# Eight transformer blocks' short attentions: the order of raw copy, raw transposes and output copies

## The chip, the cores and the metric

One Trainium2 chip, eight cores. Each core runs the same program on its own rotated copy of one batch's tokens and writes its own 256 tokens; the cores exchange nothing. The metric is device time in microseconds of the slowest core.

## The reference

Four layers follow each other on x of shape (2, 1024, 256), with 16 heads of width 16: layer 0 has self attention, cross attention to 154 context tokens and a GELU MLP; layer 1 has attention in windows of 128 tokens, a cross attention that keeps the 16 best scores of each row, and a SwiGLU MLP; layer 2 is a cross attention; layer 3 has self attention, cross attention and an MLP. Cut to what matters here:

```
scores = einsum('bqhd,bkhd->bhqk', q, k) * hd ** -0.5      # cross: k, v of the context; window: q, k, v of 128 tokens
attn   = softmax(scores, axis=-1)
out    = einsum('bhqk,bkhd->bqhd', attn, v).reshape(B, N, D)
x      = x + (out @ w + b)                                  # with gates in some layers
```

## The kernel before

The work alternates between token stages (projections, norms, MLPs) and attention stages 0 to 6: self, cross, window, topk, cross, self on the own tokens, cross on the own tokens. An attention stage goes over units p: four heads times 512 queries (256 in stages 5 and 6), eight units in stages 1, 2 and 4, four in stage 6. Each engine runs its instructions in the order written by hand in its own function; semaphores hold them where they need each other. There is no planner.

The change touches the attentions that are neither self nor topk, called short: cross (stages 1, 4 and 6) and window (stage 2). A unit there has these steps:

- `max_tile(p+2, k)` on TensorE (L1334 cross, L1338 window): score tiles for the row maxima of the unit after next, into two alternating PSUM banks; `reduce_tile` on VectorE (L1886, L1889) takes the maxima. There are M = 8 such tiles in a wide cross unit and 4 in a window unit, split into quarters `tiles[0]` to `tiles[3]`; the last two units have none. `parts(p+2)` (L1904, L1907) on VectorE splits the maxima into two bfloat16 parts.
- `turn_max(p+1)` on TensorE (L1349) transposes the parts; `rows(p+1)` on ScalarE (L1729) copies them, and a DMA puts them as rows into the stack of queries of unit p+1.
- `exp_step(p, e)`: scores on TensorE (L1378 and L1381 cross, L1373 window), exponentials on ScalarE (L1747). E is 3 in a wide cross unit, 2 in window and in stage 6. Two slots of PSUM are in turn.
- `outputs(p-1, ...)` on TensorE (L1441 cross, L1423 window): probabilities times values, into one bank, `PS_OUT`.
- `raw(p-1)` on ScalarE (L1698): copies that bank to `o_raw` in SBUF. It waits for all values of unit p-1 and for the raw transposes of p-2, and is awaited by the first values of the next unit.
- `turn_raw(p-2)` on TensorE (L1575): transposes `o_raw` into the bank `PS_MISC`. It waits for `raw(p-2)` and, through `o_ready`, for `final(p-3)`.
- `normalise(p-2)` on VectorE (L1856, L1858): reads `PS_MISC`, reciprocal of the sums, product to `o_norm`.
- `turn_norm(p-2)` on TensorE (L1583): transposes `o_norm` back into `PS_MISC`.
- `final(p-2)` on ScalarE (L1709, two instructions): reads `PS_MISC`, adds the bias of the values, writes `o_t`, the input of the next projection.

`o_raw`, `o_norm`, `PS_OUT` and `PS_MISC` are single. Behind the last unit the remaining steps run out; `turn_raw` and `turn_norm` of the last unit are handed to the next token stage as its tail, where they stand between the matmuls of the first projection.

SP's queue loads queries, keys, weights and, for units 2 and later of wide stages, the rows. VectorE shares its time in the first units with splits of queries, GpSimd adds biases and gates weights.

Of the kernel before, what the change touches and what calls it, by code (L numbers as in the profile page):

```python
# [131 lines left out]
def max_tiles(a):  # L132

    t = a[3] // P
    return {"self": t * HG * 2, "cross": t * 2, "window": t, "topk": t * 2}[a[0]]
# [146 lines left out]
def build_program(nc, ins, out):  # L282
# [3 lines left out]
    with ctx:  # L286
# [1222 lines left out]
        def short_tiles(a, p):  # L1509

            M = max_tiles(a)
            return [[]] * 4 if p + 2 >= halves(a) else [list(range(M * i // 4, M * (i + 1) // 4)) for i in range(4)]

        def pe_short(pe, s, max_tile, turn_max, exp_step, pv_step, wait_ones):

            a = ATTENTION[s]
            M, E, HV = max_tiles(a), exp_steps(a), halves(a)

            def outputs(p, first):

                steps = range(E - 1) if first else (E - 1,)
                for e in steps:
                    pv_step(p, e)

            if has_mask(a):
                wait_ones()
            for k in range(M):
                max_tile(0, k)
            turn_max(0)
            for k in range(M):  # L1530
                max_tile(1, k)
            if not has_mask(a):
                wait_ones()
            token_banks_free(pe, s)
            for p in range(HV):
                tiles = short_tiles(a, p)
                exp_step(p, 0)
                if p >= 2:
                    turn_raw(pe, s, p - 2, 0)
                if p + 1 < HV:  # L1540
                    turn_max(p + 1)
                if p:
                    outputs(p - 1, True)
                for k in tiles[0]:
                    max_tile(p + 2, k)
                exp_step(p, 1)
                for k in tiles[1]:
                    max_tile(p + 2, k)
                if p >= 2:
                    turn_norm(pe, s, p - 2)  # L1550
                if p:
                    outputs(p - 1, False)
                for k in tiles[2]:
                    max_tile(p + 2, k)
                for e in range(2, E):
                    exp_step(p, e)
                for k in tiles[3]:
                    max_tile(p + 2, k)
            turn_raw(pe, s, HV - 2, 0)
            outputs(HV - 1, True)  # L1560
            outputs(HV - 1, False)
            turn_norm(pe, s, HV - 2)
            return last_outputs(pe, s)

        def turn_raw(pe, s, p, rows):

            a = ATTENTION[s]
            hb, rb = base(s, "half"), base(s, "maxrow")
            pe.wait_ge(raw_ready, hb + p + 1)
            if rows:  # L1570
                pe.wait_ge(rows_ready, rb + p + rows)
            if p:
                pe.wait_ge(o_ready, hb + p)
            for t in range(a[3] // P):
                last = nc.tensor.transpose(ps[:, PS_MISC, t * P:(t + 1) * P], o_raw[:, t * P:(t + 1) * P], ident[:, :])  # L1575
            last.then_inc(raw_t_full, 1)

        def turn_norm(pe, s, p):

            a = ATTENTION[s]  # L1580
            pe.wait_ge(norm_ready, base(s, "half") + p + 1)
            for b in range(a[3] // (2 * P)):
                last = nc.tensor.transpose(ps[:, PS_MISC, b * P:(b + 1) * P], o_norm[:, 2 * b:2 * b + 2, :], ident[:, :])  # L1583
            last.then_inc(norm_t_full, 1)
# [129 lines left out]
        def act_attention(act, s):  # L1714
            a = ATTENTION[s]
            kind, W = a[0], a[3]
            raw, final = act_o_copies(act, s)
            if kind == "topk":
                return act_topk(act, s, raw, final)
            E, HV = exp_steps(a), halves(a)  # L1720
            eb, pb, rb = base(s, "exp"), base(s, "pv"), base(s, "maxrow")
            ring_of = probs_cross if kind == "cross" else probs
            NR = len(ring_of)

            def rows(p):
                n = 2 * HG * W // P
                act.wait_ge(rows_full, rb + p + 1)
                act.wait_ge(rows_loaded, 16 * (rb + p))
                nc.scalar.activation(max_rows[0:n, :], ps[:, turned_bank(a), :].bitcast(BF16)[0:n, 0:P], ACT.Copy).then_inc(rows_ready, 1)  # L1729

                if rows_by_sync(a, p):
                    return
                act.wait_ge(rows_ready, rb + p + 1)
                nc.scalar.dma_start(*rows_to_stack(a, p)).then_inc(rows_loaded, 16)

            def exp_step(p, e):
                n = p * E + e
                slot, ring = n % 2, ring_of[n % NR]
                act.wait_ge(exp_full, eb + n + 1)
                if n >= NR:  # L1740
                    act.wait_ge(pv_done, pb + n - NR + 1)
                if kind == "cross" and e == E - 1:
                    dst, src = ring[:, 0:W], ps[:, PS_EXP + slot * 2, 0:W]
                else:
                    dst = ring.rearrange("p (b t) -> p b t", b=2)
                    src = ps[:, PS_EXP + slot * 2:PS_EXP + slot * 2 + 2, :]
                nc.scalar.activation(dst, src, ACT.Exp, scale=SCALE).then_inc(exp_done, 1)  # L1747

            rows(0)
            if kind != "self":  # L1750
                for p in range(HV):
                    exp_step(p, 0)
                    if p + 1 < HV:
                        rows(p + 1)
                    exp_step(p, 1)
                    if p >= 2:
                        final(p - 2)
                    if p:
                        raw(p - 1)
                    for e in range(2, E):  # L1760
                        exp_step(p, e)
                raw(HV - 1)
                final(HV - 2)
                final(HV - 1)
                return
            for p in range(HV):
                for e in range(E):
                    if p and e == ACT_RAW[wide(a)]:
                        raw(p - 1)
                    exp_step(p, e)  # L1770
                    if p + 1 < HV and e == ACT_ROWS[wide(a)]:
                        rows(p + 1)
                    if p and e == ACT_FINAL[wide(a)]:
                        final(p - 1)
            raw(HV - 1)
            final(HV - 1)
# [86 lines left out]
        def dve_attention(dve, s, link, beside=None):  # L1863
# [6 lines left out]
            M, HV = max_tiles(a), halves(a)  # L1870
# [4 lines left out]
            def reduce_tile(p, k):  # L1875
                n = p * M + k
                if kind != "self" and k == 0 and p:
                    dve.wait_ge(max_parts_ready, rb + p)
                dve.wait_ge(max_full, mb + n + 1)
                src = ps[:, PS_MAX + k % 2, :]  # L1880
                if kind == "self":
                    kh, t, j = k // (HG * T), k // HG % T, k % HG
                    ins_ = nc.vector.tensor_reduce(rows_max[:, j, t, kh:kh + 1], src, AX.X, ALU.max)  # L1883
                elif kind == "cross":
                    t, jp = k // 2, k % 2
                    ins_ = nc.vector.tensor_reduce(negs[:, jp * 2:jp * 2 + 2, t], src[:, 0:2 * S].rearrange("p (a s) -> p a s", a=2),  # L1886
                                                   AX.X, ALU.max, negate=True)
                else:
                    ins_ = nc.vector.tensor_reduce(negs[:, :, k], src.rearrange("p (j s) -> p j s", j=HG), AX.X, ALU.max, negate=True)  # L1889
                ins_.then_inc(max_done, 1)  # L1890
# [23 lines left out]
            if kind != "self":  # L1914
                for k in range(M):
                    reduce_tile(1, k)
                parts(1)
                if late_split(s):
                    dve_split(dve, late_split(s), link)
                for p in range(HV):  # L1920
                    tiles = short_tiles(a, p)
                    if p >= 2:
                        normalise(p - 2)
                    for k in sum(tiles, []):
                        reduce_tile(p + 2, k)
                    if p + 2 < HV:
                        parts(p + 2)
                normalise(HV - 2)
                normalise(HV - 1)
                return  # L1930
# [417 lines left out]
```

## Time and profile before

| | |
|---|---|
| time, median of 3 runs | 1048.64 us (1045.53, 1048.64, 1061.37) |
| the profiled execution's own time | 1051.35 us |
| its span on the slowest core (7) | 1049.3 us |
| spans of all cores | 1032.9 to 1049.3 us |
| granted clock, mean of each core | 0.851 to 0.865 |
| busy, share of the span: PE, DVE, ACT, POOL | 86%, 61%, 51%, 26% |
| stage 1 (cross), stage 2 (window), stage 4 (cross), stage 6 (cross, own tokens) on core 7 | about 305 to 373, 467 to 528, 808 to 876, 990 to 1020 us |

The profile is of core 7 in one execution; times are from the span's start. PE is TensorE, PEld its weight loads, DVE VectorE, ACT ScalarE, POOL GpSimd, SP the queue of SyncE. The ends of matmuls are modelled. A granted clock of 1.00 is 2.4 GHz, 0.50 is 1.2 GHz.

### The profile page before, as it was taken

The numbers are of one execution on the slowest core, as the hardware profiler recorded it, in microseconds if no ns is written. First come the engines' busy times: TensorE is split into PE (matmuls) and PEld (weight loads), VectorE is DVE, ScalarE is ACT, GpSimd is POOL, SyncE is SP. The second block draws the span as 40 slices with busy tenths as digits, with TensorE's granted clock in tenths as the row PEclk, the third lists the DMA queues.
The fourth block names the chain that finished last, engine by engine and source line by source line (L and its number), as shares of the span: only waits on it lengthen the run. The fifth ranks groups of instructions, "written<-read, shape, count | busy, mean of one in ns | idle before, by whom it ended". The sixth has DMA issues, their size and how long they took to land.

```text
span 1049.3 us, 15805 instructions; the slowest of 8 cores (1032.9 to 1049.3 us)
## 1 busy us (share of the span) xinstructions
PE 904.9 (86%) x5152; PEld 452.0 (43%) x5152; DVE 640.0 (61%) x1852; ACT 530.3 (51%) x942; POOL 269.7 (26%) x389
## 2 busy tenths in 40 slices
PE   3989999999978899997778888889998888899577
PEld 1632222222243356655544445454645335343335
DVE  5997888887076441155479999952224756683331
ACT  1534666666735631154748888842113464167142
POOL 4514704400021430032026446722001112110021
PEclk9887999999998999985995655579999699789668
DMA  8465102000038200077023410000002310730110
GB/s 250 157 149 156 26 16 87 16 1 1 1 96 195 64 1 1 3 196 157 18 85 102 150 57 2 2 2 0 1 1 74 105 50 20 186 119 2 46 30 11
DMA packets 42231, 69.11 MB, mean 66 GB/s; under 512 B 10398, under 2 KB 30630, under 8 KB 41382
## 3 DMA queue, kind: packets, MB, share of 16 engines
q1 hardware_dynamic: 41530, 67.95, 23.7%
q8 instruction: 42, 0.69, 0.3%
q14 instruction: 39, 0.32, 0.1%
q10 hardware_dynamic: 620, 0.15, 0.1%
HBM read 51.54 MB, written 14.61 MB: 63 GB/s over the span
## 4 chain that ended last, share of the span: by engine, by line
PE 53%; DVE 21%; issue 10%; ACT 7%; DMA 4%; SPq 3%; POOL 2%; ACTq 1%; DVEq 0%; POOLq 0%
PE ps L756 9%; PE ps L732 9%; PE ps L1329 6%; DVE work L1883 6%; PE ps L1403 5%; PE ps L768 5%; DVE work L1886 3%; PE ps L1441 3%; PE ps L1364 2%; ACT work L1747 2%; DVE work L1962 2%; PE ps L1575 2%; SPq L1090 2%; PE ps L1412 1%; PE ps L1334 1%
## 5 line engine op out<-in xcount | busy, mean ns | idle before, releaser
L1747 ACT ACTIVATE work<-ps 128x1024 f32<-128x1024 f32 (+1 forms) x232 | 220.8, 983 | 157.4 <-PE ps L1364 57.4
L1883 DVE TENSOR_REDUCE work<-ps 128x1 f32<-128x512 f32 x320 | 207.0, 686 | 43.2 <-PE ps L1329 40.3
L656 POOL TENSOR_TENSOR work<-work,minus_half 128x2 f32<-128x2 f32 (+1 forms) x36 | 26.1, 728 | 424.1 <-DVE work L881 424.1
L1329 PE MATMUL ps<-work 96*128 96x512 bf16 x320 | 122.5, 419 | 9.7 <-DVE work L1883 6.7
L756 PE MATMUL ps<-work,weights 128*128 128x512 f32 (+1 forms) x224 | 99.3, 608 | 2.7 <-ACT work L797 2.7
L1886 DVE TENSOR_REDUCE work<-ps 128x2 f32<-128x308 f32 x144 | 62.5, 475 | 43.6 <-PE ps L1334 41.6
L907 DVE TENSOR_TENSOR x<-x,ps 128x512 f32<-128x512 f32 (+1 forms) x34 | 21.7, 639 | 102.9 <-PE ps L732 102.5
L1329 PEld LDWEIGHTS ps<-work 96*128 96x128 bf16 x320 | 28.6, 99 | 117.6 <-DVE work L1883 105.4
L768 PE MATMUL ps<-work,weights 128*128 128x512 f32 (+1 forms) x144 | 69.2, 634 | 9.6 <-ACT work L797 7.3
L1364 PE MATMUL ps<-work 98*128 98x512 bf16 x256 | 70.7, 393 | 3.3 <-ACT work L1747 3.1
L1856 DVE RECIPROCAL work<-ps 128x16 f32<-128x16 f32 (+1 forms) x48 | 11.8, 246 | 100.4 <-PE ps L1575 100.4
L1403 PE MATMUL ps<-work,v_ones 128*32 128x512 f32 x512 | 70.0, 618 | 0.4 <-ACT work L1747 0.4
L756 PEld LDWEIGHTS ps<-work,weights 128*128 128x128 f32 x224 | 46.5, 209 | 53.0 <-issue 50.6
L732 PE MATMUL ps<-weights,work 128*128 128x256 f32 x288 | 66.2, 392 | 2.5 <-ACTq L838 1.4
L647 POOL TENSOR_TENSOR work<-work 128x512 bf16<-128x512 f32 (+1 forms) x36 | 45.6, 1268 | 76.3 <-DVE work L869 76.3
L732 PEld LDWEIGHTS ps<-weights,work 128*128 128x128 f32 x288 | 56.2, 196 | 13.0 <-ACTq L838 2.8
L1334 PE MATMUL ps<-work 96*128 96x154 bf16 (+1 forms) x288 | 44.3, 265 | 18.8 <-DVE work L1886 5.7
L1295 POOL TENSOR_TENSOR work<-work 128x308 f32<-128x308 f32 x64 | 53.5, 835 | 26.9 <-ACT work L1800 26.0
L797 ACT ACTIVATE work<-ps,mod 128x512 f32<-128x512 f32 (+1 forms) x30 | 21.3, 762 | 76.2 <-PE ps L696 76.2
L1709 ACT ACTIVATE o_t<-ps,small 64x256 f32<-64x256 f32 (+1 forms) x96 | 43.3, 451 | 20.5 <-PE ps L1583 19.1
L1640 PE MATMUL ps<-ident,work 128*128 128x128 f32 x128 | 50.8, 402 | 1.7 <-POOL work L1295 1.6
L1641 PE MATMUL ps<-ident,work 128*26 128x128 f32 x128 | 49.6, 393 | 0.0
(143 smaller groups left out, 1542.3 us busy)
## 6 DMA issues: line engine op xcount, KB each, us to landing
q_parts<-work SPq DMA_DIRECT2D x20, 384.0 KB, 2.8
work<-q_parts SPq DMA_DIRECT2D x37, 192.0 KB, 3.6
work<-q_parts SPq DMA_DIRECT2D x37, 128.0 KB, 3.4
k_parts<-work SPq DMA_DIRECT2D x12, 384.0 KB, 2.8
work<-k_parts SPq DMA_DIRECT2D x24, 192.0 KB, 4.0
work<-k_parts SPq DMA_DIRECT2D x24, 128.0 KB, 3.5
work<-q_parts SPq DMA_DIRECT2D x37, 64.0 KB, 3.2
weights<-in_L_xcond_w_ada SPq DMA_DIRECT2D x1, 2304.0 KB, 11.2
```

The source lines that it names most:

```text
L732: last = nc.tensor.matmul(ps[:, n % 4, at * D:(at + 1) * D], src, w[:, k, :], start=(k == 0), stop=(k == ks - 1))
L756: last = nc.tensor.matmul(ps[:, n % 4, 0:W], w[:, k, mm * P:(mm + 1) * P], xt[it["xt"] % 2][:, k, 0:W], start=(k == 0), stop=(k == KT - 1))
L768: last = nc.tensor.matmul(ps[:, n % 4, 0:wq], w[:, k, col:col + P], xt[it["xt"] % 2][:, k, 0:wq], start=(k == 0), stop=(k == KT - 1))
L1295: nc.gpsimd.tensor_tensor(tk_prob(k % 2), tk_exp(k % 2), tk_rest[k % 2], ALU.subtract).then_inc(prob_ready, 1)
L1329: last = nc.tensor.matmul(dst, qs[0:R_PAIRS, j, t * P:(t + 1) * P], k_cols(a, u, R_PAIRS, j, kh * CW, CW), start=True, stop=True)
L1334: last = nc.tensor.matmul(dst[:, b * S:(b + 1) * S], qs[0:R_MAX, j, t * P:(t + 1) * P], k_cols(a, u, R_MAX, j, 0, S), start=True, stop=True)
L1364: last = nc.tensor.matmul(dst, k_cols(a, u, R_ALL, j, kt * P, P), qs[0:R_ALL, j, :], start=True, stop=True)
L1403: last = nc.tensor.matmul(out_bank[32 * j:32 * j + 32, :], v_ones[:, kt, u * HG + j, :], pr[:, j % 2 * CW:(j % 2 + 1) * CW], start=(kt == ...
L1640: nc.tensor.transpose(ps[:, PS_EXP + t % 2, j * P:(j + 1) * P], pr[:, 0:P], ident[:, :])
L1747: nc.scalar.activation(dst, src, ACT.Exp, scale=SCALE).then_inc(exp_done, 1)
L1883: ins_ = nc.vector.tensor_reduce(rows_max[:, j, t, kh:kh + 1], src, AX.X, ALU.max)
L1886: ins_ = nc.vector.tensor_reduce(negs[:, jp * 2:jp * 2 + 2, t], src[:, 0:2 * S].rearrange("p (a s) -> p a s", a=2), AX.X, ALU.max, negate= ...
```

## The change

Three functions are edited; the steps stay the same and change places. On TensorE `turn_raw(p-2)` goes from behind `exp_step(p, 0)` to behind `exp_step(p, 1)`, and `turn_norm(p-2)` from behind `tiles[1]` to the end of the unit. On ScalarE `final` runs one unit later: `final(p-3)` stands ahead of `exp_step(p, 1)` in place of `final(p-2)` behind it, so that `raw(p-1)` follows the second exponentials, and `final(HV - 3)` is added behind the loop for the unit that is left over. On VectorE `normalise(p-2)` goes from ahead of the unit's maxima to the middle of them.

```diff
@@ pe_short
                 exp_step(p, 0)
-                if p >= 2:
-                    turn_raw(pe, s, p - 2, 0)
                 if p + 1 < HV:
                     turn_max(p + 1)
...
                 exp_step(p, 1)
+                if p >= 2:
+                    turn_raw(pe, s, p - 2, 0)
                 for k in tiles[1]:
                     max_tile(p + 2, k)
-                if p >= 2:
-                    turn_norm(pe, s, p - 2)
                 if p:
                     outputs(p - 1, False)
...
                 for k in tiles[3]:
                     max_tile(p + 2, k)
+                if p >= 2:
+                    turn_norm(pe, s, p - 2)
@@ act_attention
                     if p + 1 < HV:
                         rows(p + 1)
+                    if p >= 3:
+                        final(p - 3)
                     exp_step(p, 1)
-                    if p >= 2:
-                        final(p - 2)
                     if p:
                         raw(p - 1)
                     for e in range(2, E):
                         exp_step(p, e)
+                final(HV - 3)
                 raw(HV - 1)
                 final(HV - 2)
                 final(HV - 1)
@@ dve_attention
                     tiles = short_tiles(a, p)
+                    for k in tiles[0] + tiles[1]:
+                        reduce_tile(p + 2, k)
                     if p >= 2:
                         normalise(p - 2)
-                    for k in sum(tiles, []):
+                    for k in tiles[2] + tiles[3]:
                         reduce_tile(p + 2, k)
```

## Rows read from the trace of the kernel before

**Rows 1.** The page's part 4: the whole chain by engine, shares of the span.

```profile
PE 53%; DVE 21%; issue 10%; ACT 7%; DMA 4%; SPq 3%; POOL 2%; ACTq 1%; DVEq 0%; POOLq 0%
```

**Rows 2.** Windows: length, busy us of PE, PEld, DVE, ACT, POOL, PEclk, DMA, GB/s.

```profile
506.96:511.77 4.81, 4.11 (x71) 3.16 (x71) 3.62 (x8) 3.73 (x7) 0.00 (x0) 1.00 0.02 5
846.26:852.72 6.46, 6.00 (x49) 2.42 (x47) 4.47 (x13) 4.33 (x7) 0.00 (x0) 1.00 0.36 103
...
521.00:526.00 5.00, 5.00 (x48) 3.98 (x47) 0.90 (x3) 1.54 (x3) 0.00 (x0) 0.66 0.02 3
```

**Rows 3.** The chain in the window stage, in order of time (start, us, what).

```profile
506.31 0.61 ACT work L1698
...
510.63 0.47 ACT o_t L1709
```

**Rows 4.** Timeline of one window unit: start, us, engine, line, operation, count, idle before.

```profile
506.81 1.02 ACT L1747 ACTIVATE work<-ps 128x1024 f32<-128x1024 f32 x1
...
506.96 0.66 PE L1575 MATMUL ps<-ident,work 128*128 128x128 f32 x4 [0.69 <-ACT work L1698]
...
507.55 0.23 PE L1349 MATMUL ps<-ident_bf,work 128*32 128x128 bf16 x1
...
507.66 0.26 DVE L1856 RECIPROCAL work<-ps 128x16 f32<-128x16 f32 x1 [0.31 <-PE ps L1575]
507.82 0.27 ACT L1729 ACTIVATE work<-ps 32x128 bf16<-32x128 bf16 x1
507.95 0.43 DVE L1858 TENSOR_TENSOR work<-ps,work 128x256 f32<-128x256 f32 x1
...
508.23 0.38 PE L1338 MATMUL ps<-work 96*128 96x128 bf16 x4
...
508.45 0.61 PE L1373 MATMUL ps<-work 98*128 98x128 bf16 x8
508.72 1.30 DVE L1889 TENSOR_REDUCE work<-ps 128x4 f32<-128x512 f32 x2 [0.34 <-PE ps L1338]
...
509.10 1.02 ACT L1747 ACTIVATE work<-ps 128x1024 f32<-128x1024 f32 x1 [1.01 <-PE ps L1373]
509.12 0.39 PE L1583 MATMUL ps<-ident,work 128*128 128x128 f32 x2
...
509.44 0.65 PE L1423 MATMUL ps<-work,v_ones 128*32 128x128 f32 x16
...
510.15 0.95 ACT L1709 ACTIVATE o_t<-ps,small 64x256 f32<-64x256 f32 x2
...
511.12 0.60 ACT L1698 ACTIVATE work<-ps 128x512 f32<-128x512 f32 x1
```

**Rows 5.** Timeline of the window stage: unit 2 and the tail.

```profile
490.18 1.03 PE L1373 MATMUL ps<-work 98*128 98x128 bf16 x8 [1.30 <-DMA work<-work]
...
490.59 0.65 DVE L1907 TENSOR_TENSOR work<-work 128x16 bf16<-128x16 f32 x1
...
491.00 1.06 PE L1575 MATMUL ps<-ident,work 128*128 128x128 f32 x4
...
523.24 0.95 ACT L1709 ACTIVATE o_t<-ps,small 64x256 f32<-64x256 f32 x2
```

**Rows 6.** Timeline of the wide cross stages: unit 4 of stage 1, then stage 4.

```profile
342.46 0.60 PE L1378 MATMUL ps<-work 99*128 99x512 bf16 x2 [0.57 <-DMA work<-work]
...
850.87 0.44 PE L1334 MATMUL ps<-work 96*128 96x154 bf16 x4
...
851.22 1.75 DVE L1886 TENSOR_REDUCE work<-ps 128x2 f32<-128x308 f32 x4 [0.97 <-PE ps L1334]
...
871.79 0.60 ACT L1698 ACTIVATE work<-ps 128x512 f32<-128x512 f32 x1 [2.14 <-PE ps L1441]
```

**Rows 7.** Stage 6: the chain between `final` and `turn_raw`, then the last `final`.

```profile
1018.24 0.14 issue
...
1019.77 0.73 ACT L1709 ACTIVATE o_t<-ps,small 64x128 f32<-64x128 f32 x2 [1.54 <-PE ps L1583]
```

## The prediction

> **What bounds the kernel now.** I read the page's chain first: TensorE carries half of it and VectorE a fifth [rows 1], but that is a mean over stages. The change touches four attention stages only (1, 2, 4 and 6), some 230 of 1049.3 us, so I went to each stage's own chain. In the window stage (2) the chain of a steady unit reads: `raw` on ScalarE, the raw transposes on TensorE, values, scores, second exponentials, `final` on ScalarE, and `raw` again [rows 3]. From one raw copy to the next (506.31 to 511.12) are 4.81 us. TensorE is busy 4.11 of that and ScalarE 3.73 [rows 2]: neither is full; the unit is a ring of waits. In the cross stages a unit takes 6.46 us, with TensorE busy 6.00 [rows 2], and the chain goes over VectorE's maxima and the transposed maxima; `raw` and `final` are not on it.
>
> What must be seen in the timeline [rows 4] is one resource that both orders share: bank `PS_MISC`. The raw transposes (L1575) write it, `normalise` reads it, the norm transposes (L1583) write it, `final` reads it, and by the `o_ready` wait in `turn_raw` the next raw transposes come only after that `final`. So the bank's own round is turn_raw, normalise, turn_norm, final. Before, it fits inside one unit: 506.96 to the end of the `final` begun at 510.15.
>
> **The change, part by part.** No instruction is added or removed, and none of the moved steps issues a DMA, so SP's and GpSimd's queues are passed by nothing. Waits keep their semaphores; they move.
>
> (a) *`raw(p-1)` right behind `exp_step(p,1)`.* It leaves behind it `final`, 0.97 us from 510.15 to 511.12 [rows 4]. That is the gain. But `raw(p-1)` also needs the values of unit p-1 complete, and these stand on TensorE behind (b).
>
> (b) *`turn_raw(p-2)` behind `exp_step(p,1)`.* `turn_max` and the first values move up by its 0.59 us (506.96 to 507.55) [rows 4]. It now waits for `final(p-3)` of the same unit. Queued behind it on TensorE are score tile 1, the last values (hence `raw`), and all else.
>
> (c) *`final(p-3)` between `rows(p+1)` and `exp_step(p,1)`.* ScalarE has time there: it idled before the second exponentials.
>
> (d) *`turn_norm(p-2)` last in the unit.* Behind it in TensorE's queue stands the first score pair of the next unit, for which ScalarE's next exponentials wait.
>
> (e) *`normalise(p-2)` behind half of the maxima.* On VectorE a tile of maxima now stands ahead of it, and half of them behind it.
>
> Together these close a ring that did not exist before: final(p-3), turn_raw(p-2), score tile 1, its maxima, normalise, turn_norm, exponential scores of p+1, ScalarE's exponentials, rows, final(p-2). Its length in a window unit, from [rows 4] except the first step: final's end to the transposes 0.14 [rows 7]; raw transposes 0.59; tile 1 to its maxima 0.49 (508.23 to 508.72); the maxima 0.65 (half of 1.30); normalise 0.72 (507.66 to the end of the step at 507.95); norm transposes 0.32 (509.12 to 509.44); first scores to ScalarE 0.65 (508.45 to 509.10); exponentials 1.01 (506.81 to 507.82); rows 0.27; final 0.97. Sum 5.81 us against 4.81, or 1.0 more per unit. The 0.97 of (a) is not gained: `raw` is no longer on the longest ring.
>
> Stage 2: the ring runs whole from unit 3 to unit 6, three rounds, 3 x 1.0 = 3.0. Units 6 and 7 have no score tiles; without tile, maxima and rows the round is about 4.4 (5.81 less 0.49, 0.65 and 0.27), which I take as no change. In the tail `final(5)` now comes after the last exponentials and ahead of `turn_raw(6)`, where before it ran beside other work: 0.97 + 0.14 = 1.1. Together 4.1: the copy `final(6)`, now at 523.24 [rows 5], would start near 527.3. The first units stay: unit 2 begins at 490.18 when a DMA has landed, and its `turn_max` would be held by VectorE's parts (490.59 + 0.65) as much as it is now held by the transposes [rows 5].
>
> Stage 4, cross: the same ring with two tiles of maxima ahead of normalise (0.88, half of 1.75), two more behind it ahead of the last score tile (0.88), tile to maxima 0.35, and 0.22 for that last tile, half of 0.44 [rows 6]; with the other terms as above that is 6.99 against 6.46, 0.53 per round, 1.6 for three, and 1.1 for the tail: 2.7. `raw(7)`, now at 871.79 [rows 6], would start near 874.5. Stage 1 is the same shape, but its unit 4 waits for a DMA (342.46, [rows 6]), which hides one round: 2.2. Stage 6 has four units of half width, with a `final` of 0.73 [rows 7]: turn_raw(1) now waits for final(0) and turn_raw(2) for final(1), 2 x (0.73 + 0.14) = 1.7. In the first units of the cross stages the earlier `turn_max` and values give back between nothing (where VectorE's parts or a DMA hold them) and the 0.59 of the transposes per stage; with the DMA wait and the late parts of the rows I take a third, 0.6 in all.
>
> Sum: 4.1 + 2.7 + 2.2 + 1.7 - 0.6 = +10.1 us. All of it is on the path, since each stage's last transposes lead directly to the projection of the next. On the profiled execution (1051.35, span 1049.3) that gives 1061.5; on the median of the three runs, 1048.64, which I take, 1058.7. Bounds: no row shows the new ring. If its waits overlapped to the point that only the tails count (1.1 x 3 and 0.9), the loss is 4 us; if each of the eight rounds met one more step in its way, of the size of the raw transposes (0.59), it is 15.
>
> The rows show the one-bank round directly: four steps on three engines in turn, none beside another. The Trainium skill says in Perfetto Trace Analysis, section Optimizing Tensor Performance, that independent groups should rotate through different PSUM banks, so that one is emptied while the next is filled. The trace agrees in that nothing else enters `PS_MISC` during a round. By that rule the change would pay with a second bank, and with one it would not, as the bank's round is stretched over a unit's end.
>
> **The rivals.** *A, faster: the raw copy was the limit and is freed.* If `normalise` and `turn_norm` are through before TensorE gets to the next unit's scores, the bank round costs nothing and the window ring loses its `final`: 3.84 us, which is still above ScalarE's 3.73 busy [rows 2]. Five units make -4.9; the cross stages' chain doesn't go over it, and stage 6 has one unit, -0.7: 1043. It decides where the round of 5.81 is shorter than the unit; for it speaks that `final` and `raw` stand in the chain [rows 3], against it the sum, which is 1 us longer than the unit of now and 2 longer than this rival's.
>
> *B, the losses are half.* The first rounds start from DMA waits with work in hand, and small slacks swallow part: +4, 1053.
>
> *C, slower still, the clock falls.* With the same 4.11 us of matmul in 5.81 us, TensorE idles more. In this stage the granted clock was 1.00 at 4.11 of 4.81, and it fell to 0.66 between 521 and 526, after a tail in which TensorE waited for ScalarE [rows 2]. At the lower level (1.2 GHz) the transposes took 1.06 instead of 0.66 and the score matmuls 1.03 [rows 5] instead of 0.61 [rows 4]: 0.8 per round, and 1.1 with the tile and the norm transposes in the same ratio; over four window rounds 4.5: 1063. The Trainium skill, TensorE: Matmul & The Clock Gate, section What's actually happening, has it that the array is throttled by default and that activity releases it; the fall behind the tail agrees with that. The cross stages keep TensorE busy nearly throughout and stay out of this.
>
> *D, the change is not felt:* copies and transposes move, but no longest wait changes; 1048.6. Against it stands that `final` is waited for in both orders; I count it with B.
>
> **How the numbers follow.** Forecast (+7 to +13) 0.5, B with D 0.22, C 0.18, A 0.1. The forecast is the likeliest and gives 1058.7; its own range is 1055 to 1062. The range of 8 in 10 takes in B and C and the upper bound of 15 with some spread of the runs (1045.5 to 1061.4): 1046 to 1068; A lies outside. Two per cent, about what a measurement of this kernel can tell from no change, is 21 us, twice the forecast: faster by that 0.01, within 0.92, slower 0.07 (C in more than one stage).
>
> **What would show it.** In a steady window unit after: 5.8 us from `final` to `final`, `turn_raw` waiting for `final` (o_t) and no longer for `raw`, ScalarE idle ahead of the first exponentials of a unit, `turn_max` waiting for VectorE. In the cross stage 7.0 per unit. In the tails `final` ahead of the last but one raw transposes. I am wrong if window units are at 4.5 or below, if `turn_norm` is never waited for, if `raw` ends right behind the second exponentials, or if the clock of the window stage changes.

## The result and the profile after

The changed kernel took 1067.49 us (median of four runs: 1054.97, 1066.88, 1068.09, 1072.19) against 1047.09 us for the kernel before on the same chip; the ratio is 1.0186, 95% interval 1.0136 to 1.0236 (the 1072.19 is left out of it, since the clock of a whole die was lower in that run). The 1067.49 lies 8.8 above the forecast of 1058.7, outside the forecast's own range of 1055 to 1062 and just inside 1046 to 1068. Two later comparisons of the same two kernels on other chips gave 1.0125 (1.0061 to 1.0189) and 1.0105 (1.0051 to 1.0159). In two of the three runs behind the first ratio the slowest core was one of two neighbours at a granted clock of 0.84 and a span of 1064 to 1066 us, beside cores at some 0.86 and 1041 to 1050. The third comparison has no such pair in the changed kernel and is the plainest: 1.05% of 1042 us, 11 us.

Where the time lies shows best in two profiles taken on one chip, the kernel before once more and the changed kernel once more (here the one of the third comparison). The table gives means over eight cores; a stage goes from its first exponentials to the end of its last output copy.

| us | before, again | changed, again | difference | predicted |
|---|---|---|---|---|
| stage 1 (cross) | 59.35 | 60.92 | +1.6 | +2.2 |
| stage 2 (window) | 52.15 | 56.88 | +4.7 | +4.1 |
| stage 4 (cross) | 58.10 | 59.58 | +1.5 | +2.7 |
| stage 6 (cross, own tokens) | 22.14 | 25.04 | +2.9 | +1.7 |
| given back in first cross units | in the stages | in the stages | | -0.6 |
| all other time | 845.14 | 843.13 | -2.0 | 0 |
| span | 1036.88 | 1045.55 | +8.7 | +10.1 |

The lines that follow are of the first profile of the changed kernel, core 0 (time 1054.97, span 1052.8). The whole chain by engine (it answers to [rows 1]) has moved little, TensorE from 53% to 51% and VectorE from 21% to 23%; it cannot show the change. One steady window unit and one steady cross unit, columns as in [rows 2]:

```profile
513.24:518.77 5.53, 4.45 (x72) 3.38 (x72) 3.52 (x8) 3.79 (x7) 0.00 (x0) 1.00 0.02 4
848.28:854.68 6.40, 5.83 (x47) 2.43 (x47) 4.31 (x12) 4.32 (x8) 0.00 (x0) 1.00 0.30 88
```

The window unit went from 4.81 to 5.53 at an unchanged clock of 1.00; the cross unit did not get longer (6.46 to 6.40). The chain of that window unit, where [rows 3] had raw copy and output copy:

```profile
513.24 0.23 PE ps L1349
513.47 0.52 PE ps L1423 x16
513.98 0.33 PE ps L1338 x4
514.31 0.45 PE ps L1373 x8
514.76 0.13 issue
514.89 0.63 PE ps L1575 x4
515.52 0.24 PE ps L1338 x4
...
515.82 0.57 issue
516.39 0.26 DVE work L1857
...
517.01 1.29 DVE work L1890 x2
...
518.54 0.19 DVE work L1908
...
518.77 0.24 PE ps L1349
```

The chain runs from transposed maxima to transposed maxima: values, score tile 0, scores, raw transposes (L1575), score tile 1, the wait for its maxima, `normalise` (L1857), the other two maxima, parts. `normalise` and the raw transposes stand in the middle of the maxima's own loop. In the timeline of the same unit lie the other steps (they answer to [rows 4]):

```profile
513.79 0.95 ACT L1709 ACTIVATE o_t<-ps,small 64x256 f32<-64x256 f32 x2
...
516.38 0.60 ACT L1698 ACTIVATE work<-ps 128x512 f32<-128x512 f32 x1 [0.56 <-PE ps L1423]
...
517.15 0.44 PE L1583 MATMUL ps<-ident,work 128*128 128x128 f32 x2 [0.22 <-DVE work L1859]
...
517.43 0.61 PE L1373 MATMUL ps<-work 98*128 98x128 bf16 x8
518.08 1.02 ACT L1747 ACTIVATE work<-ps 128x1024 f32<-128x1024 f32 x1 [1.09 <-PE ps L1373]
...
519.03 0.27 ACT L1729 ACTIVATE work<-ps 32x128 bf16<-32x128 bf16 x1
519.33 0.95 ACT L1709 ACTIVATE o_t<-ps,small 64x256 f32<-64x256 f32 x2
```

The raw copy (L1698) does not follow the second exponentials at once: it waits 0.56 us for the last values, which stand behind the raw transposes. The rest is the prediction's ring: `final` ends at 514.74, the raw transposes start at 514.89, `normalise`, norm transposes at 517.15, scores 517.43, exponentials 518.08, rows 519.03, `final` 519.33. From `final` to `final` it is 5.54. Two rounds of the same length go over the same raw transposes, tile and `normalise`, and the trace alone cannot say which of them holds the unit.

The tails are longer. From the start of the last exponentials to the last output copy's end, medians of the cores, before again to changed again: stage 1 7.32 to 8.84, stage 2 9.42 to 10.73, stage 4 7.31 to 10.20, stage 6 6.55 to 9.21. The end of stage 4, kernel before again, core 0:

```profile
858.81 0.59 ACT L1747 ACTIVATE work<-ps 128x512 f32<-128x512 f32 x1
858.96 0.66 PE L1575 MATMUL ps<-ident,work 128*128 128x128 f32 x4 [1.27 <-ACT work L1698]
859.55 1.07 PE L1441 MATMUL ps<-work,v_ctx 128*32 128x512 f32 x8
```

and changed again, core 1:

```profile
862.78 0.59 ACT L1747 ACTIVATE work<-ps 128x512 f32<-128x512 f32 x1
863.40 0.95 ACT L1709 ACTIVATE o_t<-ps,small 64x256 f32<-64x256 f32 x2
864.50 0.63 PE L1575 MATMUL ps<-ident,work 128*128 128x128 f32 x4 [1.69 <-ACT o_t L1709]
865.05 1.86 PE L1441 MATMUL ps<-work,v_ctx 128*32 128x512 f32 x8
...
866.66 1.95 PE L1441 MATMUL ps<-work,v_ctx_rest 128*32 128x512 f32 x8
```

The raw transposes now wait 1.69 us for `final`, which itself waits behind the last exponentials on ScalarE; on this core the values after that wait took 1.86 against 1.07, and the granted clock of its tail was 0.84. On core 2 of the same execution they wait as long and the values take what they took before:

```profile
863.22 0.63 PE L1575 MATMUL ps<-ident,work 128*128 128x128 f32 x4 [1.68 <-ACT o_t L1709]
863.78 1.06 PE L1441 MATMUL ps<-work,v_ctx 128*32 128x512 f32 x8
```

Its tail is 8.84 at a clock of 1.00, that of core 1 is 10.46. The difference that the clock makes is plainest in stage 6. Its tails on cores 4 and 5, changed again (columns as in [rows 2]):

```profile
1009.98:1017.34 7.36, 3.71 (x33) 1.59 (x33) 1.50 (x6) 3.32 (x9) 0.00 (x0) 1.00 0.00 0
1008.15:1017.73 9.58, 6.15 (x33) 2.22 (x33) 1.49 (x6) 3.33 (x9) 0.00 (x0) 0.50 0.01 2
```

In the kernel before, again, the clock of this tail is 0.91 or more on all cores, after 0.50 to 0.54 earlier in the stage; in the changed kernel four of the eight cores stay at 0.50 to the end. At a clock of 1.00 the tails of stages 1, 2, 4 and 6 grow by 1.5, 0.4, 1.5 and 0.8, together 4.3; in the mean over cores they grow by 8.0. So some 3.7 of the 10.7 us of the four stages go with tails at a lower clock. Why the clock of this tail is low on one core and not on another is not shown.

### The profile page after: what moved, and what is told of

It reads as the page before. It is cut to its first block, busy times and chain, and to the rows that moved or that the text cites. A ratio compares the mean times of both kernels' runs of the same rounds, so it can differ in the third digit from the quotient of the medians.

```text
span 1052.8 us, 15805 instructions; the slowest of 8 cores (1037.9 to 1052.8 us)
## 1 busy us (share of the span) xinstructions
PE 897.0 (85%) x5152; PEld 448.0 (43%) x5152; DVE 643.2 (61%) x1852; ACT 529.5 (50%) x942; POOL 272.1 (26%) x389
## 4 chain that ended last, share of the span: by engine, by line
PE 51%; DVE 23%; issue 9%; ACT 8%; SPq 3%; DMA 3%; POOL 2%; ACTq 0%; DVEq 0%; POOLq 0%
PE ps L756 9%; PE ps L732 8%; DVE work L1884 6%; PE ps L1329 6%; PE ps L1403 5%; PE ps L768 3%; DVE work L1887 3%; PE ps L1441 3%; PE ps L1364 2%; PE ps L1575 2%; SPq L1090 2%; ACT work L1747 2%; ACT o_t L1709 2%; PE ps L1412 1%; PE ps L1334 1%
## 5 line engine op out<-in xcount | busy, mean ns | idle before, releaser
L756 PE MATMUL ps<-work,weights 128*128 128x512 f32 (+1 forms) x224 | 91.9, 571 | 2.7 <-ACT work L797 2.7
L1857 DVE RECIPROCAL work<-ps 128x16 f32<-128x16 f32 (+1 forms) x48 | 11.7, 244 | 104.9 <-PE ps L1575 104.9
L768 PE MATMUL ps<-work,weights 128*128 128x512 f32 (+1 forms) x144 | 64.9, 602 | 9.6 <-ACT work L797 7.3
L732 PE MATMUL ps<-weights,work 128*128 128x256 f32 x288 | 63.5, 381 | 2.5 <-ACTq L838 1.4
L756 PEld LDWEIGHTS ps<-work,weights 128*128 128x128 f32 x224 | 43.4, 195 | 48.8 <-issue 46.9
## 6 DMA issues: line engine op xcount, KB each, us to landing
weights<-in_L_xcond_w_ada SPq DMA_DIRECT2D x1, 2304.0 KB, 11.5
```

The lines of the kernel that those rows point to most:

```text
L732: last = nc.tensor.matmul(ps[:, n % 4, at * D:(at + 1) * D], src, w[:, k, :], start=(k == 0), stop=(k == ks - 1))
L756: last = nc.tensor.matmul(ps[:, n % 4, 0:W], w[:, k, mm * P:(mm + 1) * P], xt[it["xt"] % 2][:, k, 0:W], start=(k == 0), stop=(k == KT - 1))
L768: last = nc.tensor.matmul(ps[:, n % 4, 0:wq], w[:, k, col:col + P], xt[it["xt"] % 2][:, k, 0:wq], start=(k == 0), stop=(k == KT - 1))
```

## Experiments

The two theories: the prediction's ring over the one bank, the norm transposes and the next exponentials; and VectorE's loop, which needs neither the norm transposes nor the exponentials. Steady window units of all kernels (from first exponentials to first exponentials; medians of the cores), stage 2 and the ratio to the kernel before on the same chip:

| kernel | window unit | stage 2, mean | ratio (95%) |
|---|---|---|---|
| before, again | 4.81 | 52.15 | |
| changed, three profiles | 5.53 | 56.0, 56.2, 56.9 | 1.0186, 1.0125, 1.0105 |
| output copy first | 5.67 | 55.07 | 1.0112 (1.0048 to 1.0175) |
| normalise earlier | 5.43 | 56.18 | 1.0122 (1.0054 to 1.0189) |
| normalise last | 8.9 to 9.6 | 70.75 | 1.0443 (1.0374 to 1.0512) |
| norm transposes next unit | 5.53 | 55.47 | 1.0097 (1.0064 to 1.0131) |
| that, normalise last | most 7.1 to 7.5 | 61.77 | 1.0227 (1.0202 to 1.0251) |
| raw copy freed another way | 4.72 | 52.41 | 1.0002 (0.9979 to 1.0025) |
| last unit as before | 5.53 | 58.06 | 1.0172 (1.0120 to 1.0223) |
| score tile 1 first | 4.93 to 4.99 | 54.91 | 1.0105 (1.0073 to 1.0136) |
| that, norm transposes next unit | 4.98 | 53.88 | 1.0066 (1.0041 to 1.0092) |

**The changed kernel once more.** No edit.

> The changed kernel once more, unedited, to size the change over all eight cores. Working theory: the four stages with short attentions together are 11 us longer on every core (stage 1 +1, stage 2 +6, stage 4 +1.5, stage 6 +2.7, as in the first run of the change), and nothing else is; then the span of the median core rises by 7 to 11 us, and whatever the slowest core loses above that (some 9 us of 20 in the first comparison) goes with a pair of cores at a lower granted clock (0.84 against 0.86) that the kernel before shows as well. Rival: the change itself costs 20 us on every core, in places outside these stages; then the median core rises by 15 to 20 too.

Measured: 1062.28 in the profiled run, ratio 1.0125. The span of the median core rose by 11.5 us (1037.5 to 1049.0, medians of the runs), just above the theory's 7 to 11, and not by 15 to 20 as for the rival; that of the slowest core stands 10 to 14 us above it, one of a pair at 0.84, and such pairs appear in the kernel before as well.

**Output copy first.**

```diff
@@ ScalarE
+                    if p >= 3:
+                        final(p - 3)
                     exp_step(p, 0)
                     if p + 1 < HV:
                         rows(p + 1)
-                    if p >= 3:
-                        final(p - 3)
                     exp_step(p, 1)
```

> The changed kernel with the output copy of unit p-3 moved up, ahead of the first exponentials of unit p instead of behind the rows. Theory of the one-bank ring (the prediction's: output copy, raw transposes, score tile, maxima, normalise, norm transposes, next exponential scores, exponentials, rows, output copy): the ring loses exponential scores 0.65, exponentials 1.01 and rows 0.27, so a steady window unit falls from 5.53 to about 4.5 or to what bounds it next, 4.8; stage 2 is 3 to 5 us shorter than with the change. Theory of VectorE's loop (transposed maxima, values, exponential scores, raw transposes, score tile 1, maxima, normalise, maxima, parts, transposed maxima): the output copy is in no step of it, a unit stays at 5.3 to 5.6 and stage 2 within 1 us of the changed kernel's 56.0.

Measured: 5.67, so the ring as I had written it is not relieved. But the edit does not take the exponentials out of the ring, it puts them behind `final`. The chain, core 0 (norm transposes at 505.14 ahead of it, at 510.66 behind):

```profile
506.43 0.57 ACT work L1747
...
507.35 0.26 ACT work L1729
...
507.75 0.38 PE ps L1338 x4
...
508.58 0.44 PE ps L1575 x4
```

It is a ring over norm transposes, `final`, exponentials, rows, score tile, scores and raw transposes: the same engines in turn, in another order. The 5.67 lies just above the 5.3 to 5.6 that VectorE's loop expected, and it came from another cause, so the experiment decides nothing between the two. The cross unit grew too, from 6.41 to 6.68.

**Normalise earlier.**

```diff
-                    for k in tiles[0] + tiles[1]:
+                    for k in tiles[0]:
                         reduce_tile(p + 2, k)
                     if p >= 2:
                         normalise(p - 2)
-                    for k in tiles[2] + tiles[3]:
+                    for k in tiles[1] + tiles[2] + tiles[3]:
```

> The changed kernel with normalise one quarter of the maxima earlier on VectorE: behind the maxima of the first tiles alone, ahead of those of the second. One-bank ring: score tile 1 (0.49) and its maxima (0.65) leave the ring, a window unit falls from 5.53 to 4.4 to 4.8. VectorE's loop: normalise still waits for the raw transposes and still stands ahead of the last maxima and parts, so the loop loses nothing but the overlap of normalise with the score tile: 5.0 to 5.5, and stage 2 stays within 2 us of the changed kernel's 56.0.

Measured: 5.43, only 0.1 less than changed and within what VectorE's loop expected; the gain that the ring expected did not come. The chain, core 0, shows why:

```profile
506.42 0.14 issue
506.56 0.64 PE ps L1575 x4
...
507.22 0.27 DVE work L1857
...
507.51 0.42 DVE work L1859
507.94 0.61 DVE work L1890
...
508.60 0.40 PE ps L1338 x4
508.99 0.23 PE ps L1583 x2
```

`normalise` is early, but the norm transposes at the unit's end stand behind the last score tile, which needs the bank that the delayed maxima free. Here the chain is the prediction's ring whole: on over scores, exponentials, rows, `final` and again the raw transposes. So that ring exists, 5.44 long.

**Normalise last.**

```diff
-                    for k in tiles[0] + tiles[1]:
-                        reduce_tile(p + 2, k)
-                    if p >= 2:
-                        normalise(p - 2)
-                    for k in tiles[2] + tiles[3]:
+                    for k in sum(tiles, []):
                         reduce_tile(p + 2, k)
                     if p + 2 < HV:
                         parts(p + 2)
+                    if p >= 2:
+                        normalise(p - 2)
```

> The changed kernel with normalise last on VectorE, behind all maxima and the parts of the unit. VectorE's loop: normalise (0.72) no longer stands between the maxima and the parts, the loop falls from 5.53 to about 4.8, and stage 2 is 3 to 4 us shorter than with the change. One-bank ring: the second half of the maxima (0.65) and the parts (0.2 to 0.4) enter the ring, and a window unit rises to 6.4 to 7.4; stage 2 is 4 to 8 us longer.

Measured: 8.9 to 9.6 per window unit and 1.0443 for the kernel. VectorE's loop alone is out: without the norm transposes' wait it would have given 4.8. The ring's direction is right and its size, 6.4 to 7.4, too low. The timeline, core 0, shows what the norm transposes and the next exponentials wait for, and the window below it (columns as in [rows 2]) what came on top: the granted clock fell to 0.56. How much of the excess over 7.4 is the clock's, the run does not separate.

```profile
513.51 0.69 PE L1583 MATMUL ps<-ident,work 128*128 128x128 f32 x2 [2.15 <-DVE work L1859]
...
515.08 1.02 ACT L1747 ACTIVATE work<-ps 128x1024 f32<-128x1024 f32 x1 [3.67 <-PE ps L1373]
```

```profile
490.00:520.00 30.00, 20.41 (x215) 15.98 (x211) 10.26 (x22) 10.14 (x16) 7.55 (x11) 0.56 0.29 73
```

**Norm transposes in the next unit.**

```diff
                 exp_step(p, 0)
+                if p >= 3:
+                    turn_norm(pe, s, p - 3)
                 if p + 1 < HV:
                     turn_max(p + 1)
...
-                if p >= 2:
-                    turn_norm(pe, s, p - 2)
+            turn_norm(pe, s, HV - 3)
             turn_raw(pe, s, HV - 2, 0)
```

> The changed kernel with the norm transposes taken from the end of unit p-1 to behind the first exponential scores of unit p; all else as changed. Theory of TensorE's order (what remains of the prediction's ring: the norm transposes, with the whole wait for normalise ahead of them, stand in front of the next unit's scores): the ring is cut, since the wait now lies beside the exponentials, and a steady window unit falls from 5.53 to 4.8 to 5.0; stage 2 is 2 to 4 us shorter than the changed kernel's 56. Theory of VectorE's loop (normalise wedged between maxima delays parts, transposed maxima, and through the queue the raw transposes): no norm transposes in it, so a unit stays at 5.3 to 5.5 and stage 2 at 55 to 56.

Measured: 5.53, where VectorE's loop had expected 5.3 to 5.5 and TensorE's order 4.8 to 5.0; the cross unit went from 6.41 to 6.24. The chain, core 0:

```profile
500.42 0.23 PE ps L1349
...
501.94 0.13 issue
502.07 0.63 PE ps L1576 x4
...
503.57 0.26 DVE work L1858
...
504.20 1.29 DVE work L1891 x2
...
505.95 0.23 PE ps L1349
```

With the prediction's ring cut, the other round holds the unit at the same length, which is 5.53 from 500.42 to 505.95. The 0.13 ahead of the raw transposes is `final`: it started at 500.98, behind the rows, and took 0.95. So `final` and the single bank still take part, only on the short way from transposed maxima over rows.

**That, and normalise last.** The edit just shown and that of "normalise last" together.

> The previous kernel, and normalise last on VectorE as well, behind maxima and parts. TensorE's order: late normalise cost 3.4 us per unit only because the norm transposes stood ahead of the next scores; here it costs nothing, a window unit is at 4.4 to 5.0. VectorE's loop: it is cut too, so this theory also gives 4.4 to 5.0, but only here and not in the previous kernel. If a unit is above 5.5 both are wrong and something else in the changed order (the raw transposes behind the second scores) sets the unit. Whole kernel: 0 to +6 us against the kernel before, as the stages' ends still run longer by 1 each.

Measured: most units 7.1 to 7.5, and 1.0227: both expectations missed. The edit had put the norm transposes ahead of the transposed maxima on TensorE. On core 0 parts end at 503.22, `normalise` at 503.85, the norm transposes run at 503.90, and only then, at 504.33, the transposed maxima. The granted clock was lower besides, 0.67 between 495 and 515. The edit made a new round and tells nothing of the old ones.

**Raw copy freed another way.** The kernel before, with

```diff
                 if p:
                     outputs(p - 1, True)
+                if p >= 2:
+                    turn_norm(pe, s, p - 2)
                 for k in tiles[0]:
...
                     max_tile(p + 2, k)
-                if p >= 2:
-                    turn_norm(pe, s, p - 2)
@@ ScalarE
-                    exp_step(p, 1)
                     if p >= 2:
                         final(p - 2)
+                    exp_step(p, 1)
                     if p:
                         raw(p - 1)
```

> The kernel before with one part of the change got in another way: the output copy of p-2 goes ahead of the second exponentials, so the raw copy follows them at once as in the change, while raw transposes stay behind the first scores and the norm transposes move up ahead of the first score tile. If the raw copy behind the output copy was the limit of the window unit, as the chain of the kernel before has it, a unit falls from 4.81 to 4.2 to 4.6 and stage 2 from 50.0 to 47 to 49, the kernel by 1 to 4 us. If the raw copy was only last in a chain of equals, a unit stays at 4.7 to 4.9; if the norm transposes now hold the score tiles and the maxima, it rises to 5.0 to 5.5 and the kernel is 2 to 5 us slower.

Measured: a unit of 4.72 and the same time as before. The raw copy right behind the second exponentials is worth 0.09 per unit here, not the 0.97 of the output copy ahead of it. The chain of this unit goes over the maxima, the transposed maxima, values and scores, and the norm transposes that the edit moved stand in it with 0.37; whether the gain would be larger with them elsewhere is not shown.

**The kernel before once more.** No edit.

> The kernel before, unedited, profiled beside the next two. In all kernels run so far that carry an edit, the token stages between stages 1 and 2 and between 2 and 4 are 4.4 and 2.4 us shorter than in the first profile of the kernel before (96.9 against 101.35, 285.1 against 287.45), and unit 2 of the window stage starts 3 us later after its stage's start. If this is the work of the edits, the kernel before shows 101 and 287 again here. If it belongs to that one execution, it shows 97 and 285 here, unit 2 starts about 10.5 us after unit 1 as in the others, and then of the 6 us that stage 2 seemed to lose some 3 are no loss of the change.

Measured: 96.96 and 285.35 between the stages, and unit 2 began 10.5 us after unit 1. Those differences belonged to the first execution of the kernel before, and the comparisons by stage use this profile.

**The changed kernel a third time.** No edit.

> The changed kernel, unedited, timed beside the kernel before on this chip. Sum of the parts seen so far: two to three longer rounds of the window stage at 0.7 each (1.4 to 2.2), tails +1.5 in stages 1 and 4, +1 to +1.6 in stage 2, +1.9 in stage 6: 7 to 9 us on the median core, and the same on the slowest where no pair of cores is at a lower clock (ratio 1.007 to 1.010). If the change also makes cores fall to a lower clock more often, the slowest core loses 12 to 20 (ratio 1.012 to 1.02) and more than two runs in three have cores at 0.84.

Measured: 1.0105; the median core rose by 9.8 us (1035.8 to 1045.5, medians of the runs compared), none of the six runs has a pair at 0.84, while the kernel before on the same chip has some. So the pairs come without the change and the change without the pairs; its own cost is 9 to 11 us, a little over what the parts gave.

**Last unit as before.**

```diff
                 exp_step(p, 0)
+                last = p == HV - 1
+                if last:
+                    turn_raw(pe, s, p - 2, 0)
...
-                if p >= 2:
+                if p >= 2 and not last:
                     turn_raw(pe, s, p - 2, 0)
...
+                if last:
+                    turn_norm(pe, s, p - 2)
                 if p:
                     outputs(p - 1, False)
...
-                if p >= 2:
+                if p >= 2 and not last:
                     turn_norm(pe, s, p - 2)
@@ ScalarE
                     exp_step(p, 1)
+                    if p == HV - 1:
+                        final(p - 2)
                     if p:
                         raw(p - 1)
...
-                final(HV - 3)
```

> The changed kernel with the last unit of each stage in the order of before (raw transposes behind the first scores, norm transposes ahead of the last values, output copy of the last but two ahead of the raw copy). If the tails carry the loss that the prediction gave them, the stretch from the last exponentials to the last output copy falls from 8.84 to 7.3 in stages 1 and 4, from about 10 to 9.0 in stage 2 and from 8.6 to 6.6 in stage 6; the kernel gains 5 to 6 us against the changed one, and what is left against before is 2 to 4 us of the steady rounds. If the tails only shift work that the next projection waits for in any case, those stretches shorten but the time between stages grows by as much, and the kernel stays within 2 us of the changed one.

Measured: 1.0172 against 1.0105 for the changed kernel on the same chip; the intervals overlap a little, but the mean span over cores is longer too, 1054.5 against 1045.5. So both expectations missed. The stretch behind the last exponentials did fall to 7.32 in stages 1 and 4, to 10.31 in stage 2 and to 8.25 in stage 6. But the last unit grew by more, from its first to its last exponentials: in stage 2 from 2.03 to 4.38, in stages 1 and 4 from 4.33 to 7.24 and 7.89, in stage 6 from 1.67 to 3.72. The timeline of stage 2, core 0 (line numbers of the edited kernel; L1714 is `final`, L1580 the raw transposes):

```profile
518.30 0.95 ACT L1714 ACTIVATE o_t<-ps,small 64x256 f32<-64x256 f32 x2
...
519.40 0.63 PE L1580 MATMUL ps<-ident,work 128*128 128x128 f32 x4 [2.18 <-ACT o_t L1714]
...
521.46 1.02 ACT L1752 ACTIVATE work<-ps 128x1024 f32<-128x1024 f32 x1 [2.20 <-PE ps L1373]
```

The raw transposes wait for the output copy of the unit before, which stands behind the first exponentials, and ScalarE's second exponentials wait for the scores behind them. An output copy one unit late and raw transposes early do not go together with one bank; the tail's loss was not had back by this edit of the last unit.

**Score tile 1 first.**

```diff
-                if p >= 2:
-                    turn_raw(pe, s, p - 2, 0)
                 for k in tiles[1]:
                     max_tile(p + 2, k)
+                if p >= 2:
+                    turn_raw(pe, s, p - 2, 0)
```

> The changed kernel with the raw transposes one step further back on TensorE, behind score tile 1 instead of ahead of it. Theory so far: two rounds of equal length share the stretch raw transposes, score tile 1, its maxima, normalise; one goes on over the norm transposes, scores, exponentials, rows and output copy (5.54 in the trace of the changed kernel), the other over the remaining maxima, parts, transposed maxima, values and scores (5.53). With the swap the maxima of tile 1 (0.57 of waiting) and the transposes (0.63) lie side by side, both rounds lose 0.6 to 0.8, and a steady window unit falls from 5.53 to 4.8 to 5.0; stage 2 is 2 to 3 us shorter, the tails stay as changed, the kernel is 3 to 5 us better than the changed one. Rival: the raw transposes' wait for the late output copy sets the unit wherever they stand; then a unit stays at 5.4 to 5.6.

Measured: 4.93 to 4.99, as the theory of two rounds with a shared stretch expected; the rival's 5.4 is out. The chain, core 1: the raw transposes follow the tile, and the wait of 0.57 and `normalise` are gone from it.

```profile
500.39 0.23 PE ps L1349
...
501.92 0.23 PE ps L1338 x4
502.14 0.44 PE ps L1575 x4
...
505.29 0.23 PE ps L1349
```

Stage 2 is 2 us shorter than in the changed kernel. The whole kernel, at 1.0105, is not measurably better than the changed one, where 3 to 5 us were expected. The same edit lengthened the steady cross unit from 6.41 to 6.67: there the raw transposes now stand in the chain between score tiles and values. Stages 1 and 4 take 62.05 and 60.09, after 60.92 and 59.58, and the four stages together 201.84 instead of 202.42. The tails (8.84, 9.41, 8.84 and 9.13) and the first units remain.

**That, and norm transposes in the next unit.** The edits of "score tile 1 first" and of "norm transposes in the next unit" together.

> The same swap, and the norm transposes behind the next unit's first scores besides. Alone that move left a window unit at 5.53, since VectorE's round remained. Theory so far: with the swap VectorE's round is 4.8, the other is cut, and a window unit is at 4.8, as in the kernel before; cross units at 6.0 to 6.3. Stages 1, 4 and 6 still end 1.5 to 2.5 later, so the kernel is still 3 to 6 us above the kernel before. Rival as in the kernel without the second move: 5.4 to 5.6.

Measured: 4.98 in the window, 0.2 above the expectation; the chain, core 0, has the raw transposes with 0.53 ahead of the values and the last score tiles on TensorE. The cross unit, expected at 6.0 to 6.3, stayed at 6.67. The ratio is 1.0066 for the kernel, the best of those with the late output copy, and still slower than before.

No kernel here beats the kernel before. Whether a second bank for the raw transposes would was not tried.

## Why the prediction was right in the sum and wrong in its parts

**Direction and sum.** Slower by 10.1 us was predicted; a stage sum of 10.7 and a span of 8.7 us more were measured on one chip, and some 20 in the first comparison, where pairs of cores at a lower clock came on top. The four stages carry it. That the sum agrees is partly luck, as terms too large and too small made up for each other. Up to the start of their last exponentials, stages 1, 2 and 4 were to lose 5.1 (the rounds less what is given back) and lost 2.1. In the tails behind it they were to lose 3.3 and lost 5.7, and stage 6 was to lose 1.7 and lost 2.9 (means over cores).

**The ring.** The reason behind it held: `final`, raw transposes, `normalise` and norm transposes share one bank, and with `final` late and the raw transposes behind the second scores they reach over a unit's end. Its size was off: 5.81 predicted, 5.54 in the trace. The mis-sized term is the step from tile 1 to its maxima, taken as 0.49 from [rows 4] and 0.26 now (515.52 to 515.78), mostly because the tile starts before the modelled end of the raw transposes; the other terms are off by 0.06 or less. And one step failed: that this ring alone holds the unit. The norm transposes moved out of it left 5.53, because the edit of VectorE, part (e), which I had only counted as a term of the ring, makes a second round. It puts `normalise`, which before ran where VectorE waited for tiles, between the maxima. Only taking the shared stretch apart (score tile 1 first) shortened the unit by more than 0.1.

**The round count in stage 2.** Three rounds of 1.0 were counted. Measured, from first exponentials to first exponentials (medians of the cores, before again to changed again): units 2 to 3 5.70 to 6.44, 3 to 4 5.17 to 5.47, then twice 4.81 to 5.53. So the first units did not stay, and the steady rounds cost 0.72 each, of which there are two and not three.

**Cross stages.** 6.99 per unit was predicted and 6.40 measured: this step failed. There the ring was 0.59 too long (tile to maxima 0.17 for 0.35, transposes beside the scores 0.22 for 0.32, rows 0.92 behind the exponentials' start instead of 1.01, and the others a little), so it closes at a little less than the 6.46 that the unit took before. It, or the place of the norm transposes on TensorE, still counted there: with these moved into the next unit the cross unit went on to 6.24. The predicted 1.6 of stage 4's rounds and 1.1 of stage 1's are not there; up to the last exponentials these stages got 1.0 and 0.2 shorter.

**Tails.** 1.1 each was predicted: 1.5 in stages 1 and 4 at the high clock (7.32 to 8.84). The missing part is ScalarE's last exponentials, 0.62 from 862.78 to 863.40, behind which `final` stands: the raw transposes started 0.15 behind the start of these exponentials and now start 1.72 behind it. In stage 2 it is 0.4 at the high clock (8.99 to 9.41). Stage 6 lost 2.9 instead of 1.7, 2.3 of it in the tail, of which 0.8 is there at the high clock (6.54 to 7.36).

**The rivals.** A fell: the kernel got slower, and where the raw copy was freed another way it was worth 0.09 per unit. B's slack was there in the cross rounds, but the tails took more than it gave back. D fell, as all three intervals lie above 1. C fell for the steady unit, whose clock stayed at 1.00, but a lower clock showed in two places, and the first carries about a third of the loss. In tails TensorE's wait of 1.69 is followed on some cores by values at 1.86 and 1.95 instead of 1.07 and 1.04, which is why stage 4's median tail is 10.20 and not 8.84; three of the eight cores kept 8.84 to 8.86. The prediction had put no clock term into its tails. And with `normalise` last, where TensorE was busy 20.41 of 30 us, the clock was 0.56. The Trainium skill, TensorE: Matmul & The Clock Gate, section What's actually happening, has the throttled state as the default that activity lifts; both rows agree with it. On core 2 a wait of 1.68 did not bring the lower clock.

## What to carry to other kernels

Before moving a step later to free another, list for each engine's queue which loop it enters: here freeing the raw copy was worth 0.09 us, while raw transposes and `normalise` left places where their engines waited anyway and entered the loop of the maxima. When two rounds of equal length share a stretch, cutting either shows little; work on the shared stretch, and look at what the same order does to stages of another shape, where it can cost as much. The sums of single durations came out too long for both rings here (5.81 for 5.54, 6.99 for 6.40), as some joints overlap. A tail has to be priced with everything that stands ahead of the moved step on its engine, and at both clocks.

## What was not expected

Two profiles of the same unedited kernel differ in a stretch by as much as the change moves a stage: 101.35 and 96.96 us between stages 1 and 2, 49.99 and 52.15 in stage 2, with spans within 3 us of each other in the mean (1039.86 and 1036.88). A loss of 6 us in stage 2 read from the first pair of profiles was 4.7 on one chip.
